# A two-layer graph attention kernel: VectorE's order in a quad of the projections, and leftover edge tiles one by one

**Profiler page.** One profiled execution on the slowest core, in us unless ns is written; L12 is line 12 of the kernel. 1 busy time (PEld: TensorE's weight loads), 2 busy tenths in 40 slices (PEclk: granted clock), 3 DMA queues, 4 the chain that ended last, 5 costly groups with the idle time before them and its releaser, 6 DMA issues. The chain is left out here.

```text
span 2742.3 us, 56532 instructions
## 1 busy us (share of the span) xinstructions
PE 2191.0 (80%) x16936; PEld 1541.4 (56%) x16937; DVE 1634.1 (60%) x4663; ACT 459.0 (17%) x974; POOL 1346.6 (49%) x1559
## 2 busy tenths in 40 slices
PE   1286888872999999999699288887488888888686
PEld 0186676751666666666366288886255455455343
DVE  6664777776567667765476555555355555554354
ACT  1242111112111221211011211111111111111111
POOL 1520000002888878786576200000488888888585
PEclk9999999985999999999799699998699999999798
DMA  3343444433899999998496444443688888888483
GB/s 114 124 172 123 141 143 143 142 108 129 307 338 321 330 330 334 332 329 302 157 317 209 147 146 144 143 144 114 195 286 282 290 295 284 283 293 271 146 289 119
DMA packets 205625, 604.60 MB, mean 220 GB/s; under 512 B 43612, under 2 KB 50944, under 8 KB 205423
## 3 DMA queue, kind: packets, MB, share of 16 engines
q0 software_dynamic: 113120, 380.96, 40.8%
q1 hardware_dynamic: 92302, 221.68, 24.2%
HBM read 628.84 MB, written 56.14 MB: 250 GB/s over the span
## 5 line engine op out<-in xcount | busy, mean ns | idle before, releaser
L1312 POOL DMA_INDIRECT whi<-xl_d,idx_t x686 | 744.9, 1086 | 161.2 <-issue 153.9
L199 POOL TENSOR_TENSOR spare<-spare 128x1 f32<-128x1 f32 x510 | 143.3, 281 | 943.6 <-DVE idx_t L1022 807.8
L1453 DVE TENSOR_TENSOR arena<-arena 128x256 f32<-128x256 bf16 (+1 forms) x1000 | 272.0, 323 | 285.1 <-PE ps L1663 241.0
L1603 PE MATMUL ps<-whi,arena 128*64 128x384 f32 x1600 | 316.7, 522 | 117.0 <-DMA whi<-xl_d,idx_t 79.3
L1312 POOL DMA_INDIRECT wlo<-xl_d,idx_t x294 | 336.0, 1143 | 84.2 <-issue 83.0
L1598 PE MATMUL ps<-whi,arena 128*64 128x256 f32 x2400 | 288.7, 389 | 44.8 <-DVE arena L1453 35.9
L1625 PE MATMUL ps<-whi,wlo 128*128 128x384 f32 (+1 forms) x1100 | 254.2, 371 | 0.0
L1598 PEld LDWEIGHTS ps<-whi,arena 128*64 128x64 f32 x2400 | 162.4, 138 | 142.9 <-issue 67.1
L1603 PEld LDWEIGHTS ps<-whi,arena 128*64 128x64 f32 x1600 | 107.2, 142 | 240.8 <-issue 181.0
L1598 PE MATMUL ps<-wlo,arena 128*64 128x256 f32 x1640 | 211.2, 390 | 18.5 <-DMA wlo<-xl_d,arena 14.8
L1625 PEld LDWEIGHTS ps<-whi,wlo 128*128 128x128 f32 x1100 | 191.5, 192 | 54.0 <-issue 45.1
(11 more groups left out here) (286 smaller groups left out, 3281.7 us busy)
## 6 DMA issues: line engine op xcount, KB each, us to landing
arena<-qrow_d SPq DMA_DIRECT2D x208, 256.0 KB, 3.4
arena<-hT_d SPq DMA_DIRECT2D x50, 384.0 KB, 3.1
arena<-in_x SPq DMA_DIRECT2D x48, 384.0 KB, 3.3
xl_d<-arena SPq DMA_DIRECT2D x50, 256.0 KB, 2.2
arena<-xl_d SPq DMA_DIRECT2D x25, 512.0 KB, 7.0
hT_d<-arena SPq DMA_DIRECT2D x25, 512.0 KB
arena<-hT_d SPq DMA_DIRECT2D x25, 512.0 KB, 3.6
wlo<-hT_d SPq DMA_DIRECT2D x25, 512.0 KB
```

What stands on the lines that cost most here:

```text
L199: return pool.tensor_tensor(spare[:, slot:slot + 1], spare[:, 7:8], spare[:, 7:8], ALU.mult)
L1312: return pool.indirect_dma_start(out=buf, out_offset=None, in_=xl_d[n][:, :], in_offset=bass.IndirectOffsetOnAxis(ap=ap, axis=0), bounds_c ...
L1453: last = nc.vector.tensor_tensor(wone[:, i % SLOTS, g, :, :], onehot[par][:, g, i, :].unsqueeze(1).to_broadcast([P, H, HALF]), w_w[par][:, ...
L1603: nc.tensor.matmul(rows_of(agg[par][b], g)[:, 0:CUT], weights[:, 0, :], rows[:, b * CUT:(b + 1) * CUT], start=begin, stop=False, skip_grou ...
```

**Starting point.**

| what | value |
|---|---|
| median of 3 runs | 2749.1 us (2747.25 to 2754.16) |
| profiled execution: its time, its span | 2744.02 us, 2742.3 us |
| TensorE busy (matmul) | 2191.0 us (80%) |
| VectorE busy | 1634.1 us (60%) |
| GpSimd busy | 1346.6 us (49%) |
| mean granted TensorE clock | 0.934 of full speed |
| source picks of layer 1, first to last | begin at 252.1 us, end by 610 us |
| source picks of layer 2, last | 1914.9 us |
| executions of the leftover body | 10, five in each layer, from 1293.6 us and from 2531.4 us |

**Task.**

```python
def gat_conv(x, edge_index, W, a_src, a_dst, bias, heads, out_ch, concat):
    ei = _add_self_loops...                       # here: edges sorted by dst, self loops in them
    xl = (x @ W).reshape(n, heads, out_ch)
    alpha_src = einsum('nhc,hc->nh', xl, a_src); alpha_dst = einsum('nhc,hc->nh', xl, a_dst)
    e = leaky_relu(alpha_src[src] + alpha_dst[dst], 0.2)
    e = exp(e - segment_max(e, dst)[dst])
    alpha = e / (segment_sum(e, dst)[dst] + 1e-16)
    out = segment_sum(xl[src] * alpha[:, :, None], dst)
    return (out.reshape(n, heads * out_ch) if concat else out.mean(axis=1)) + bias

h = relu(layernorm(x)); h0 = h
h = relu(layer_norm(gat_conv(h, W1, heads=4, out_ch=256), g1, be1)) + (h0 @ Wr1 + br1)   # 768 -> 1024
h = layer_norm(gat_conv(h, W2, heads=1, out_ch=768), g2, be2) + (h @ Wr2 + br2)          # 1024 -> 768
return x + h
```

**Patch.** In `project`, VectorE's order in a quad was: wait for the bank, three one-hots, mask, sum of the picked values, product with the mask, drain that frees the bank, branch for far tiles, sum of the product. It becomes: mask, wait for the bank, sum, product, drain that frees the bank, three one-hots, branch, sum of the product. In `leftover`, the loop's count becomes the number of edge tiles beyond ten, where it was the number of batches of five, and its body treats one.

```diff
-                    nc.vector.tensor_scalar(tl[0:NW, 2:3], tl[0:NW, 2:3], float(-SPAN), None, ALU.add)
-                    dve.drain()
-                    nc.vector.tensor_scalar(batches[0:NW, :], iota[0:NW, 0:-(-TE // BATCH)], float(BATCH), tl[0:NW, 2:3], ALU.mult, ALU.is_lt)
-                    dve.drain()
-                    nc.vector.tensor_reduce(tl[0:NW, 2:3], batches[0:NW, :], AX.X, ALU.add).then_inc(dve_steps, 1)
+                    nc.vector.tensor_scalar(tl[0:NW, 2:3], tl[0:NW, 2:3], float(-SPAN), 0.0, ALU.add, ALU.max).then_inc(dve_steps, 1)
...
                     def compare(g, par, s, turn):
-                        dve.wait_ge(pick_done, done0 + g + 1)
                         dve.wait_ge(row_in[s], 16 * turn + row0 + 16)
...
-                    def collect(g, par, s=0, far=None):
+                    def collect(g, par):
...
                         dve.drain().then_inc(pick_free, 1)
-                        if far is not None:
-                            compare_rest(g, par, s, far)
-                        last = nc.vector.tensor_reduce(gathered_e[:, ds(g * QUAD * H, QUAD * H)].rearrange("p (a h) -> p a h", a=QUAD),
+
+                    def sum_sources(g):
+                        return nc.vector.tensor_reduce(gathered_e[:, ds(g * QUAD * H, QUAD * H)].rearrange("p (a h) -> p a h", a=QUAD),
                                                        chosen[:, :].rearrange("p (a h t) -> p a h t", a=QUAD, t=NT), AX.X, ALU.add)
-                        if far is not None:
-                            last.then_inc(row_free, 1)
+
+                    def quad(g, par, s, turn, far):
+                        collect(g, par)
+                        compare(g, par, s, turn)
+                        compare_rest(g, par, s, far)
+                        sum_sources(g).then_inc(row_free, 1)
...
-                        compare(g, par, s, i)
-                        collect(g, par, s, more)
+                        quad(g, par, s, i, more)
...
-                    collect(G, 0)
-                    collect(G + 1, 1)
+                    for m in range(2):
+                        collect(G + m, m)
+                        sum_sources(G + m)
+                        dve.drain()
...
-            got_x = [sem(f"ag{n}_xgot{m}") for m in range(BATCH)]
+            got_x = sem(f"ag{n}_xgot")
...
                             with eng.Fori(0, more) as j:
-                                for m in range(BATCH):
-                                    body(start(lo + SPAN + BATCH * j + m), off * BATCH + BATCH * j + m, off + j, m, g)
+                                body(start(lo + SPAN + j), off + j, g)
...
-                        pe.wait_ge(got_x[m], 16 * j + 16)
+                        pe.wait_ge(got_x, 16 * e + 16)
```

More of the change, by code:

```diff
@@ L29 @@
 TCOL = TE + SPAN + 6
-BATCH = 5
 ROWSTEP = 8192
@@ L216, in setup @@
             itile = arena[:, 4608:4608 + NW]
-            batches = arena[:, 11024:11024 + -(-TE // BATCH)]
             gfwd = arena[:, 4700:4700 + QUAD]
@@ L888, in tq @@
                             split_lo(i + 1, 1 - slot)
-                        compare(g, par, s, i)
-                        collect(g, par, s, more)
+                        quad(g, par, s, i, more)
                     def plain(g, par, more):
-                        compare(g, par, g % QUAD, NT)
-                        collect(g, par, g % QUAD, more)
+                        quad(g, par, g % QUAD, NT, more)
                     dve.drain().then_inc(lo_ready, 1)
@@ L1017, in _ @@
                     for g in range(2):
-                        lo = nc.s_assert_within(dve.value_load(lo_i[0:1, g:g + 1], min_val=0, max_val=TE), 0, TE + BATCH,
+                        lo = nc.s_assert_within(dve.value_load(lo_i[0:1, g:g + 1], min_val=0, max_val=TE), 0, TE + 1,
                                                 skip_runtime_bounds_check_because="a half starts in front of an edge tile, or behind the last")
@@ L1275, in start @@
             def start(k):
-                return nc.s_assert_within(k, 0, TE + BATCH, skip_runtime_bounds_check_because=
+                return nc.s_assert_within(k, 0, TE + 1, skip_runtime_bounds_check_because=
                                           "every half starts in front of an edge tile, or behind the last")
@@ L1314, in gather, with half_x @@
                                                        bounds_check=NPAD - 1, oob_is_err=False)
-                    def half_x(k, e, j, m, g):
+                    def half_x(k, e, g):
                         pool.wait_ge(idx_x_ready, e + 1)
                         hold(pool, SLOTS).then_inc(held_x, 1)
-                        gather(gbuf[2 * SLOTS], idx_x).then_inc(got_x[m], 16)
+                        gather(gbuf[2 * SLOTS], idx_x).then_inc(got_x, 16)
                     def node_tile(t, par, begin=0):
@@ L1565, in node_tile @@
                         pair(t, 9, par)
-                        leftover(dve, some, t, lambda k, e, j, m, g: half_x(k, e, t, g))
+                        leftover(dve, some, t, lambda k, e, g: half_x(k, e, t, g))
                         if before is not None:
@@ L1605, in weighted, with half_x @@
                                 yield
-                    def half_x(k, e, j, m, par, g):
+                    def half_x(k, e, par, g):
                         pe.wait_ge(wone_x_ready, e + 1)
@@ L1673, in node_tile @@
                                 residual(t, 1, i - 6)
-                        leftover(pe, some, t, lambda k, e, j, m, g: half_x(k, e, j, m, par, g))
+                        leftover(pe, some, t, lambda k, e, g: half_x(k, e, par, g))
                         for bank in (*agg[par], ps[4 + par]):
```

**Estimate beforehand.** TensorE was taken to pace the projections, losing time before its source picks; leftovers were a serial round trip through VectorE, GpSimd's gather and TensorE. Sum: 2749 - 35 - 52 = 2662 us, range 2640 to 2692.

**Outcome.** Faster: a run takes 4.2% less time than it did.

| | before | after |
|---|---|---|
| median | 2748.18 us (2744.08 to 2754.16, 4 runs) | 2632.45 us (2631.92 to 2634.25, 4 runs) |
| span of the profiled execution | 2742.3 us | 2632.5 us |
| mean granted TensorE clock | 0.934 | 0.95 |

The ratio is 0.9578, with a 95% interval of 0.956 to 0.9597. The kernel is 115.7 us faster.

A forecast was written before the change was run, and what follows sets the result against it.

The forecast's parts named there:

- both terms of the sum: Whole kernel: 35 us saved in the projections and 52 us in the aggregation's leftover rounds, taken off 2749 us.
- Four of five rounds go, twice: 8 x 6.47 = 52 us.: Aggregation leftovers: one edge tile passes ten per layer, so four rounds of 6.47 us go in each layer.
- the next gathers queue behind the leftovers: Aggregation: the next tile's gathers wait behind leftover rounds, so the 52 us saved are all in the open.
- the prediction's 26: Aggregation of layer 2: its part of the 52 us, from four saved rounds of 6.47 us.
- About 0.4 us less per waiting quad ... 28 us: Projections: mask, sum and product go ahead, shortening the path to TensorE's picks in some 70 waiting quads.
- with the branch 35 us: Projections: 28 us from the shorter path plus some more from the overlapped far-tile branch, taken as 35 us.
- can now overlap with running compares, which should remove some more: Projections: the far-tile branch behind the drain, 120.7 us of issue time, overlaps with compares; no separate saving given.
- The strongest way to the other side: TensorE waits 0.35 us for one-hots in 208 quads (73 us), leftovers save nothing: 2822 us; slower given 0.02.
- That the half really has five tiles: Aggregation, part of the slower case: the half needs all five leftover tiles, so fewer rounds save nothing.

**Why the prediction was right or wrong.**

The prediction had the kernel at 2662 us (2640 to 2692), 87 us faster. It took 2632.45 us, 115.7 us faster, below the range. The direction and both savings were right; both terms of the sum were too small, since each left out a cost of the old kernel.

**The main cause.** Two savings in separate stages. In the aggregation four of the five leftover rounds of each layer went, which had added nothing and had held up GpSimd's gathers: with the leftover loop alone the kernel took 2672.08 us instead of 2750.89 us. In the projections VectorE's new order shortened TensorE's waits, and in layer 2 TensorE no longer fell to 1.2 GHz behind them: with VectorE's order alone the kernel took 2701.53 us.

**"Four of five rounds go, twice: 8 x 6.47 = 52 us."** One edge tile was left over in each layer, as said, and four rounds went. The traces of the two kernels show 62.9 us in the two stages (38.5 and 24.4). The step that failed is that a round costs its own time. First, the round of layer 2 was taken for both: in layer 1 rounds follow each other by 7.36 us (GpSimd's 1309.69 to 1317.05), which makes 29.4 us of the 38.5. Secondly, GpSimd paces the aggregation and runs 14 us ahead of TensorE. It has to wait for TensorE before the second round, and in layer 1 its gathers for the next node tile start 40.8 us after the first leftover gather instead of 3.1 us. With two rounds instead of one the two stages grew by 14.8 and 13.9 us, twice a round's time. That the next gathers queue behind the leftovers was in the prediction, but not as a price. In layer 2 the account is less sharp: GpSimd's next gathers come 33.9 us earlier (35.9 us after the first leftover gather before, 2.0 us after it now), but the stage gained only 24.4 us, no more than the prediction's 26. That stage varies: in the traces of all runs with five rounds it took 822.1 to 829.0 us, in those with one round 792.5 to 797.7 us, 30.4 us apart in the mean. For layer 1 the same means are 36.6 us apart, 939.0 and 902.4. The Trainium skill (DMA: Bandwidth & Descriptors, section SWDGE vs HWDGE vs iDMA) says that an irregular transfer goes by GpSimd, where software writes its descriptors; the trace agrees, with about 1.03 us of GpSimd per gather, and 2.7 us from one pair of gathers to the next.

**"About 0.4 us less per waiting quad ... 28 us", and with the branch 35 us.** The two projections gave 14.9 and 32.1 us, 47.0 in all. The waits for picks fell by 21.5 us (105.0 to 83.5), so the path alone was overstated. The failed step is the sum's blindness to TensorE's clock. In layer 2 TensorE waited 1.53 us behind every split of a node tile, 24 times. Behind 14 of these waits the matmuls ran at 1.2 GHz for a while and the quad took 3.83 to 4.30 us, where the others took 2.75 to 2.90 us; over 310 us the mean granted clock was 0.93. The new order cut the wait to 1.18 us, and the clock stayed at 1.00. The 14 slow quads took 19 us more than 14 of 2.75 us. The waits themselves fell from 54.8 to 40.5 us. Together that is about 33 us, beside the 32.1 us of the stage. Two runs bear it out. With the source one-hot moved behind the others, which brought the wait to 1.78 us, the clock fell to 0.94 and the stage grew by 27.0 us. With the old order but ScalarE's high part of the next node tile made earlier, which cut the longest steady wait to 0.77 us, the clock was 1.00 and the stage 41.9 us shorter than before: 23.4 us of waits, and the 19 us of the slow quads. The trace before had shown it: the mean granted clock is 1.00 in layer 1's projection and 0.93 in layer 2's.

The Trainium skill (TensorE: Matmul & The Clock Gate, section A second HAM failure mode: psum-queue depth-cycling) says that short pauses of TensorE between groups of matmuls can swing its clock between the two levels, at a price paid between the groups. The trace agrees on the swing; here the price shows in the quad right behind the pause, where the matmuls on a node tile's low part (`hTlo`), half of which stand in that quad, had a mean of 389 ns before and 337 ns after.

**The branch "can now overlap with running compares, which should remove some more".** It removed more than some. The issue time before the last sum fell from 120.2 to 5.9 us, and VectorE's quad in layer 1 became shorter than TensorE's (2.69 us, where it was 3.05 us), so that TensorE's steady quads went from 3.05 to 2.93 us. With a further drain put ahead of the branch, layer 1's projection took 388.6 us, 32.6 us more than without it. Of layer 1's 14.9 us, 7.2 us are waits for picks (50.2 to 43.0); the rest is left to the shorter steady quads.

**The strongest way to the other side**, TensorE waiting 0.35 us for the source one-hot in all 208 quads, did not come: TensorE waits for it in about 80 of them, and outside the quads at and right behind a split and at the ends of a projection it arrives first. That the half really has five tiles did not hold either.

**What stays open.** The medians differ by 115.7 us, the profiled spans by 109.8 us; the kernel before varies more between runs (10 us) than the changed one (2.3 us), and layer 2's projection with unchanged code took 361.8 us in one trace and 354.8 us in another, so its 32.1 us are good to some 7 us only. Why only some of the waits of 1.5 us and more are followed by a slow quad, 14 of 24 in layer 2 before and 3 of 24 of up to 1.74 us in layer 1 with the source one-hot last, was not found.

**What to carry to other kernels.**

Price a wait of TensorE by what follows it, too: where the granted clock of a stage is below 1.00 and the matmuls right behind a short wait are slow, a few tenths of a microsecond off the wait can bring back several times as much. Where one engine runs ahead and paces a loop, a rare serial detour costs its lead and not only the detour; keep rounds that add nothing out of it. And put a branch behind work that may still run, not behind a drain: here about 0.55 us per quad went out of sight so.

**What the runs showed of the hardware.**

- TensorE's granted clock in layer 2's projection was 0.93 with a wait of 1.53 us in every fourth quad, 0.94 with 1.78 us, and 1.00 with 1.18 us (VectorE's new order) or 0.77 us (the old one). In layer 1's projection it was 1.00 with 1.19 us and 0.98 with up to 1.74 us. Slow quads of 3.8 to 4.3 us came behind 14 of 24 such waits of 1.53 us and 12 of 24 of 1.78 us in layer 2, behind 3 of 24 of up to 1.74 us in layer 1, and behind none of the shorter ones.
- A branch of VectorE directly behind a drain showed 0.54 to 0.60 us of idle time in the quads looked at, 120.2 us over 212 sums; behind three operations still in the queue it showed 5.9 us over 212 sums.
